# Running the first expert blocks of a decoder layer beside the end of its last attention batch

### What does this kernel compute?

```python
x = layernorm(x + attn(x, Wq, Wk, Wv, Wo, gamma, beta))
x = layernorm(x + xattn(x, ctx, Wq, Wk, Wv, Wo, bo))       # 8 heads of 64, softmax over 1601 keys
x = layernorm(x + ffn(x, gate_w, w1, w2, w3))

def ffn(xf):                                               # xf: 2048 tokens x 256
    probs = softmax(xf @ gate_w.T)
    weights, idx = top_k(probs, 2)
    weights = weights / weights.sum(-1)
    out = (silu(xf @ w1[e].T) * (xf @ w3[e].T)) @ w2[e].T  # for the two chosen e of each token
    return sum over k of out[idx[k]] * weights[k]
```

### What was edited?

The plan is made twice. After the third batch is routed, the counts of three batches give the first 17 blocks (`EARLY`), full ones only; after the last batch, the counts of four batches give the other 23 entries (`REST`), 22 of which are run. The third batch's routing and scatters move to earlier tiles (`LAST_ROUTING`), and the first three blocks are read within the last pair. The steps that stood in `EPILOGUE` are placed within the first eleven blocks (`FINISH`). The weights w1 and w3 are loaded when the last pair begins, w2 after the last scores; buffers are laid out anew for that. In the last pair the sums of the last four tiles are made by TensorE and not by GpSimd. In every pair the values of tile 11 are issued together with those of tile 12. The diff, cut to its core:

```diff
+EARLY = TOP * (B - 1) * T // P - (E - 1)
+REST = NBT - EARLY
...
+        LAST_ROUTING = {(1, 6): [("ft", 0)], (1, 9): [("ft", 1)], (1, 10): [("gate",), ("choose", 0)],
+                        (1, 11): [("choose", 1)], (1, 12): [("choose", 2)], (2, 0): [("choose", 3), ("choose", 4)],
+                        (2, 1): [("choose", 5)], (2, 2): [("expo",), ("choose", 6)], (2, 4): [("choose", 7)],
+                        (2, 6): [("ranks",), ("settle", 0)], (2, 7): [("settle", 1)], (2, 8): [("settle", 2)],
+                        (2, 9): [("counts",), ("plan", 0), ("settle", 3)], (2, 10): [("settle", 4)], (2, 11): [("settle", 5)],
+                        (2, 12): [("plan", 1)], (3, 0): [("plan", 2), ("scatter", 0)], (3, 1): [("plan", 3), ("scatter", 1)],
+                        (3, 2): [("scatter", 2)], (3, 3): [("plan", 4), ("scatter", 3)], (3, 4): [("plan", 5)],
+                        (3, 5): [("plan", 6)], (3, 6): [("plan", 7)], (3, 10): [("load", 0), ("load", 1), ("load", 2)]}
+        q3 = PAIRS - 1
+        FINISH = {(0, 1): [("total", q3), ("hout", q3, 0)], (1, 0): [("hout", q3, 1)], (1, 1): [("omul", q3)], (2, 0): [("osplit", q3)],
+                  (3, 0): [("wo", q3, 0)], (3, 1): [("wo", q3, 1)], (4, 0): [("stats",), ("rsqrt",)], (4, 1): [("norm",)],
+                  (5, 0): [("ft", 0)], (5, 1): [("ft", 1)], (6, 0): [("gate",)] + [("choose", n) for n in range(3)],
+                  (6, 1): [("expo",)] + [("choose", n) for n in range(3, 8)], (7, 0): [("ranks",), ("settle", 0)],
+                  (7, 1): [("counts",), ("plan", 0), ("settle", 1), ("settle", 2)], (8, 0): [("settle", n) for n in range(3, 6)],
+                  (8, 1): [("scatter", 0), ("scatter", 1), ("plan", 1), ("plan", 2), ("plan", 3)],
+                  (9, 0): [("scatter", 2), ("scatter", 3), ("plan", 4), ("plan", 5)], (9, 1): [("plan", 6), ("plan", 7)],
+                  (10, 0): [("plan", 8), ("plan", 9)], (10, 1): [("plan", 10)]}
...
+        BY_PE = 4
+        def last_sums(b, p, t):
+            return b == B - 1 and p == PAIRS - 1 and t >= NL - BY_PE
...
-            sp.wait_ge(x2_ok, NT * B + 1)
+            sp.wait_ge(misc_mm, misc(B - 1, ("mrow", PAIRS - 1)) + 1)
...
+            sp.wait_ge(st_mm, U * B)
+            load_down(0)
...
-                        if j >= 1:
+                        if j >= 1 and not last_sums(b, p, j):
                             add(b, p, j)
...
+            for j in range(NBLK):
+                for s in FINISH.get((j, 0), []):
+                    step(B - 1, s)
+                if j >= 1:
+                    results_out(j - 1)
+                for s in FINISH.get((j, 1), []):
+                    step(B - 1, s)
...
+            def block_in(j):
+                if j == 0:
+                    act.wait_ge(tab_ok, 1)
+                    act.wait_ge(sc_ok, 16 * TOP * (B - 1) * NT)
+                if j == EARLY:
+                    act.wait_ge(tab_ok, 2)
+                    act.wait_ge(sc_ok, 16 * TOP * B * NT)
...
+            def plan(b, n):
+                late = b == B - 1
+                cols = slice(EARLY, NBT) if late else slice(0, EARLY)
...
+                if n == 3:
+                    rt(dve.tensor_reduce(incl[:, :], upto_n[:, :, :], AX, ALU.add))
+                    if not late:
+                        settled()
+                        rt(dve.tensor_scalar(incl[:, :], incl[:, :], float(EARLY), None, ALU.min))
...
+                if kind == "counts":
+                    pe.wait_ge(taken_ok, 2 * b + 2)
+                    for e in range(b + 1):
+                        mm = pe.matmul(bank(7, E), ones[:, :], tally[:, e, :], start=(e == 0), stop=(e == b))
...
+                if last_sums(b, p, j):
+                    pe.wait_ge(misc_ok, misc(b, ("total", p)))
+                    for half, rows in heads(p):
+                        pe.matmul(PS[rows, 7, :], sum64[0:LROWS[j], :], PX[0:LROWS[j], u % NP, half, :], start=(j == NL - BY_PE), stop=False)
...
-                        if u >= 1:
+                        if j == 0 and u >= 1:
+                            values_t(b, u - 2)
                             values_t(b, u - 1)
-                        elif not first:
+                        elif j == 0 and not first:
+                            values_t(b - 1, U - 2)
                             values_t(b - 1, U - 1)
+                        elif 1 <= j < NL - 1:
+                            values_t(b, u - 1)
...
                 up(j, 0, e)
                 if j >= 1:
                     hidden_turn(j - 1)
+                for s in FINISH.get((j, 0), []):
+                    step(B - 1, s)
                 up(j, 1, e)
                 if j + 1 < NBLK:
                     block_turn(j + 1)
                 if j >= 1:
                     down(j - 1, last_e)
+                for s in FINISH.get((j, 1), []):
+                    step(B - 1, s)
```

More of the change, by code:

```diff
@@ L62, in decoder_layer @@
         bet = keep("bet", [P, SF])
-        bo_t = keep("bo_t", [P, D])
         neg_half = keep("neg_half", [P, NT])
@@ L74, in decoder_layer @@
         sx = stage_buffers(both)
+        WOh, WOl = sx("WOh", [P, PAIRS, D], f32r), sx("WOl", [P, PAIRS, D], f32r)
+        bo_t = sx("bo_t", [P, D])
         WQh, WQl = sx("WQh", [P, KC, INNER], f32r), sx("WQl", [P, KC, INNER], f32r)
@@ L95, in decoder_layer @@
         g_t = ss("g_t", [P, 2, 32])
+        Vn = ss("Vn", [P, NT, D])
+        raw = ss("raw", [P, 4, 1024])
+        feat = ss("feat", [P, NT, 2 * D])
         QX = ss("QX", [P, NT, SH, 4, SF], f32r)
@@ L111, in decoder_layer @@
         sxx = stage_buffers(xs_)
+        c_raw = sxx("c_raw", [P, 2, 2, BW])
+        c_tmp = sxx("c_tmp", [P, BW], f32r)
+        Ch = sxx("Ch", [P, L], f32r)
+        Cl = sxx("Cl", [P, L], f32r)
+        Cc = sxx("Cc", [P, L], f32r)
+        x1_h, x1_l = sxx("x1_h", [P, KC, T], f32r), sxx("x1_l", [P, KC, T], f32r)
+        mxp = sxx("mxp", [P, 2, 2, NT, NB])
+        mx = sxx("mx", [P, 2, NT, P], f32r)
+        unit = sxx("unit", [P, P], f32r)
         first = ExitStack()
@@ L142, in decoder_layer @@
         xs = TR[:, :, :].rearrange("p a t -> p (a t)").rearrange("p (i d) -> p i d", d=D)
-        O = sxx("O", [P, T])
+        O = O_raw
         OHL = sxx("OHL", [P, 2, T], f32r)
@@ L151, in decoder_layer @@
         lower, upto = sxx("lower", [P, E, E]), sxx("upto", [P, E, E])
-        ramp = sxx("ramp", [P, 5, P], i32)
+        ramp = sxx("ramp", [P, 3, P], i32)
         region = sxx("region", [P, NT, E])
@@ L169, in decoder_layer @@
         wsum, wrec = sxx("wsum", [P, NT]), sxx("wrec", [P, NT])
+        count, spare = sxx("count", [P, E]), sxx("spare", [P, E])
+        filled = sxx("filled", [P, E, P // E])
+        nblk, begun = sxx("nblk", [P, E]), sxx("begun", [P, E])
+        upto_n = sxx("upto_n", [P, E, E])
+        incl = sxx("incl", [P, E])
+        past, past_n = sxx("past", [P, REST, E]), sxx("past_n", [P, REST, E])
+        own_e = sxx("own_e", [P, REST, E])
+        e_raw, excl, limit = (sxx(n, [P, REST]) for n in ("e_raw", "excl", "limit"))
+        within, row_f = sxx("within", [P, REST]), sxx("row_f", [P, REST])
+        e_f, void = sxx("e_f", [P, NBT]), sxx("void", [P, NBT])
+        table = sxx("table", [P, 2, NBT], i32)
+        XB = sxx("XB", [P, 3, RW])
+        goal_f = sxx("goal_f", [P, NBT])
+        goal_u = sxx("goal_u", [P, NBT], u32)
+        share = sxx("share", [P, NBT, 2])
         xs_.close()
@@ L175, in decoder_layer @@
         sf = stage_buffers(fs)
+        sf("under_w13", [P, 2 * PAIRS * D])
         W13 = sf("W13", [P, E, 2, KC, FF])
[L177 to L195, removed]
+        sf("under_px", [P, 1024 + 4096])
         gl = sf("gl", [P, 2, FF])
@@ L206, in decoder_layer @@
         ln_r2 = sf("ln_r2", [P, 2, NT])
-        yl = sf("yl", [P, B, NT, TOP * D])
+        sf("under_w2", [P, 2048])
+        W2 = sf("W2", [P, E, FC, D])
+        fs.close()
+        ts = ExitStack()
+        stl = stage_buffers(ts)
+        stl("under_yl", [P, 2 * PAIRS * D])
+        yl = stl("yl", [P, B, NT, TOP * D])
+        ts.close()
         XG = nc.dram_tensor("XG", (E * SLOTS_E, RW), f32, kind="Internal").ap()
         Y = nc.dram_tensor("Y", (B * T * TOP, D), f32, kind="Internal").ap()
-        fs.close()
         def bank(k, n=512, rows=P):
@@ L272, in decoder_layer @@
         ld_e, w_ok = [sem(f"ld_e{k}") for k in range(2)], sem("w_ok")
+        ld_d, w2_ok = [sem(f"ld_d{k}") for k in range(2)], sem("w2_ok")
         iota_ok, low_ok, tok_ok = sem("iota_ok"), sem("low_ok"), sem("tok_ok")
         rt_sh, rt_ex, route = (sem(n) for n in ("rt_sh", "rt_ex", "route"))
-        taken_ok, ct_mm, slot_ok, sc_ok, tab_ok = (sem(n) for n in ("taken_ok", "ct_mm", "slot_ok", "sc_ok", "tab_ok"))
+        taken_ok, slot_ok, sc_ok, tab_ok = (sem(n) for n in ("taken_ok", "slot_ok", "sc_ok", "tab_ok"))
         xb_in = [sem(f"xb_in{k}") for k in range(3)]
@@ L337, in early @@
             if not first:
```

(151 more changed lines are left out.)

38 lines of the change are left out of this document (9 added, 29 removed).

### What did one profiled run look like?

The page is one execution under the profiler, slowest core; times in us unless marked ns, Lnnn a source line. Parts: engine busy times, 40 slices in busy tenths (PEclk is TensorE's granted clock), DMA queues, the critical chain, the costliest instruction groups (busy, mean ns, idle before and its releaser), DMA issues.

```text
span 1434.5 us, 19521 instructions
## 1 busy us (share of the span) xinstructions
PE 1224.5 (85%) x6450; PEld 703.8 (49%) x6450; DVE 760.1 (53%) x1401; ACT 587.5 (41%) x1015; POOL 686.3 (48%) x601
## 2 busy tenths in 40 slices
PE   4488888875899999999999999999996439999990
PEld 3255455543455555555545555555552316666660
DVE  6575848556336674465755557645553323333325
ACT  2365555652344454344544445444443012222222
POOL 0033333342358775577785767866679111111112
PEclk8698878895899999999999999999999569999996
DMA  5590000010000010000100000000000461111104
GB/s 180 174 315 19 1 1 0 0 47 24 0 1 1 0 47 1 1 1 1 47 30 1 1 1 24 23 8 1 0 1 23 172 235 43 43 45 44 44 29 176
DMA packets 33128, 64.77 MB, mean 45 GB/s; under 512 B 4349, under 2 KB 22526, under 8 KB 32768
## 3 DMA queue, kind: packets, MB, share of 16 engines
q1 hardware_dynamic: 23328, 32.41, 6.9%
q10 hardware_dynamic: 6304, 22.76, 5.0%
q0 software_dynamic: 3408, 8.46, 1.6%
HBM read 53.06 MB, written 28.51 MB: 57 GB/s over the span
## 4 chain that ended last, share of the span: by engine, by line
PE 69%; DVE 17%; issue 6%; ACT 4%; DMA 2%; POOL 1%; ACTq 1%; DVEq 0%; SPq 0%; POOLq 0%
PE PS L1645 15%; PE PS L1656 11%; PE PS L1712 10%; PE PS L1552 9%; PE PS L1729 5%; DVE mxp L1269 3%; PE PS L1565 3%; PE PS L225 2%; PE PS L1459 2%; PE PS L1448 2%; PE PS L1469 2%; PE PS L227 2%; PE PS L226 2%; PE PS L1721 1%; PE PS L1626 1%
## 5 line engine op out<-in xcount | busy, mean ns | idle before, releaser
L625 POOL TENSOR_TENSOR acc<-acc,PX 128x1024 f32<-128x1024 f32 (+1 forms) x176 | 419.5, 2383 | 122.2 <-ACT PX L866 115.3
L866 ACT ACTIVATE PX<-PS 128x1024 f32<-128x1024 f32 (+1 forms) x208 | 213.1, 1025 | 267.9 <-PE PS L1645 263.1
L1269 DVE TENSOR_REDUCE mxp<-PS 128x2 f32<-128x804 f32 x256 | 241.8, 988 | 131.7 <-PE PS L1565 131.1
L1656 PE MATMUL PS<-PX,V 128*64 128x512 f32 (+1 forms) x832 | 223.2, 616 | 1.2 <-ACT O_raw L824 1.2
L561 POOL TENSOR_SCALAR_AFFINE_SELECT A<-A 128x128 f32<-128x128 f32 x256 | 87.7, 355 | 215.9 <-ACT A L762 213.8
L1712 PE MATMUL PS<-W,XBT 128*128 x312 | 148.8, 600 | 1.3 <-ACT XBT L908 1.3
L676 POOL DMA_INDIRECT Y<-yb,goal_u x39 | 38.4, 984 | 207.9 <-DVE yb L1371 207.9
L762 ACT ACTIVATE A<-PS 128x512 f32<-128x512 f32 (+3 forms) x256 | 99.4, 437 | 92.7 <-PE PS L1459 85.4
L1645 PEld LDWEIGHTS PS<-QH,KH 64*128 64x128 f32 (+1 forms) x416 | 38.1, 180 | 152.1 <-issue 94.7
L1459 PE MATMUL PS<-qT,kT 128*128 128x512 f32 (+3 forms) x256 | 87.4, 416 | 25.9 <-ACT A L762 20.7
L1645 PE MATMUL PS<-QH,KH 64*128 64x512 f32 (+1 forms) x416 | 103.8, 495 | 1.2 <-ACT MR L851 0.7
(11 more groups left out here) (264 smaller groups left out, 2123.2 us busy)
## 6 DMA issues: line engine op xcount, KB each, us to landing
W<-in_w SPq DMA_DIRECT2D x24, 512.0 KB
XB<-XG ACTq DMA_DIRECT2D x39, 130.0 KB, 2.1
yl<-Y SPq DMA_DIRECT2D x8, 512.0 KB, 6.7
X<-in_x SPq DMA_DIRECT2D x1, 2048.0 KB, 11.8
out<-X SPq DMA_DIRECT2D x8, 256.0 KB, 2.1
xt_raw<-in_xt SPq DMA_DIRECT2D x3, 512.0 KB, 4.2
c_raw<-in_ctxt SPq DMA_DIRECT2D x6, 200.0 KB, 2.4
c_raw<-in_ctxt SPq DMA_DIRECT2D x12, 100.0 KB, 2.5
```

The source lines that it names most:

```text
L625: ins = pool.tensor_tensor(sums[0:r], sums[0:r], PX[0:r, (NL * p + t) % NP, :, :], ALU.add)
L866: act.activation(PX[0:r, u % NP, :, :], PS[0:r, score_buffer(u):score_buffer(u) + 2, :], ACT.Exp, scale=XD ** -0.5)\
L1269: dve.tensor_reduce(mxp[:, p % 2, :, v % NT, v // NT:v // NT + 1].rearrange("p a o -> p (a o)"), PS[:, k:k + 2, 0:BW], AX, ALU.max)\
L1656: mm = pe.matmul(PS[rows, 4, :], V[0:LROWS[j], j, P * p + XD * half:P * p + XD * half + XD], PX[0:LROWS[j], u % NP, half, :], start=(j == ...
```

### How fast was the old version?

| what | us |
| --- | --- |
| median of three runs | 1440.73 |
| lowest and highest run | 1436.18 and 1441.02 |
| the profiled execution | 1436.64 |
| its span | 1434.5 |
| TensorE busy (share of the span) | 1224.5 (85%) |
| GpSimd busy | 686.3 (48%) |
| VectorE busy | 760.1 (53%) |
| ScalarE busy | 587.5 (41%) |
| last values of cross-attention end | 1100.7 |
| first expert product | 1169.5 |
| last expert product ends | 1400.6 |

### Did it help?

Run time went down by 2.9%.

The changed kernel takes 1397.31 us (median of four runs, 1395.73 to 1398.59) against 1440.08 us before (1436.18 to 1441.02): a ratio of 0.9708, 95% interval 0.9686 to 0.9729, or 42.8 us less. The prediction was 1391 us with a range of 1377 to 1410. The profiled executions differ by less, since the one before was among its fastest (1436.64) and the one after among its slowest (1398.59): their spans are 1434.5 and 1396.6 us, 37.9 us apart.

A forecast was written before the change was run, and what follows sets the result against it. The prediction took the kernel as bound first by a chain, then by TensorE. Terms: 69 - 7 - 4 - 4 - 8 - 2 + 3 = 47 us, rounded to 50; 1440.7 - 50 = 1391 us, range 1377 to 1410.

The forecast's parts named there:

- The gap: Between attention's last values and the first expert product: TensorE's 69 us of idling can go, filled with block work.
- first fill: At the start of the blocks: the first fill gives back 2 us of the gain.
- The expert stage: The full 231 us of 39 blocks: block work stays, with finishing work and waits added and the cold start returned.
- finishing work: TensorE's finishing work, now between blocks: costs about 7 us at full clock.
- in-order waits: Between blocks, TensorE waits on normalisation, choice of experts and ranks: a few of 2 to 3 us, 8 us in all.
- the cold start: First expert block: 5.82 us where two later products take 1.72 each; about 3 us returned.
- The way to a slower kernel: Some twenty finishing steps each stall TensorE about 4 us, 80 us in all, giving about 1455 us; chance of slower 0.04.
- The end of cross-attention: Last pair and the routing before it: some 4 us lost there, plus about 4 us for TensorE's eight sums.
- the last pair and the denser routing before it: GpSimd's eight scatters move ahead of its additions, which hardly keep pace with the exponentials: some 4 us lost.
- the eight sums that TensorE makes: In the last pair, eight TensorE sums replace four GpSimd additions: cost about 4 us.
- the plan's own idle time: Reason given for rounding the 47 us gain up to 50: this idle time vanishes too.

The follow-up runs named there:

- serial finish: Changed kernel with all finishing steps put in one place instead of spread over the blocks: 1424.54 us with early weights, 1426.5 us with late weights.
- the five variants: Five follow-up edits of the changed kernel: finishing steps in one place 1424.54 us (late weights 1426.5, blocks read last 1436.67), later scatters 1397.22, no sums on TensorE 1393.64.

### Why was the prediction right in its mechanism and somewhat too low?

**The main cause.** Between the last copy of the attention's output and the first expert product lay 68.75 us in the kernel before, and TensorE was busy for only 16.53 of them, with finishing steps. In the changed kernel 1.84 us are left, because blocks of the first three batches stand there and the steps lie between them. Two more kernels divide the gain. With the finishing steps in a row and the first blocks read only after the last batch's scatters, but the weights early, the time was 1436.7 us, practically that of before (1438.0 in the runs beside it). With the first blocks read ahead and the steps in a row behind block 0's first product it was 1424.5. With the steps also spread over the blocks, which is the change, it was 1397.3. So spreading the steps is worth 27.2 us, and taking scatter, landing and read out of the chain 12.1 us.

The profiles agree. From the copy of the third pair's output to the end of the execution the four kernels took 318.7 us (the change), 345.8 (steps in a row), 358.5 (blocks read last too) and 362.4 us (before), which is 27.1, 12.7 and 3.9 us apart.

The early weights by themselves are worth little while the steps stand in a row: with late weights the serial finish took 1426.5 us, 2.0 us more, and 5 us more in the profiles by the same count. The spread kernel with late weights can't exist in this form, since its first block wants weights before the last batch is normalised; it was not tried.

**The gap: right.** The prediction said that the 69 us can go and that 2 us of first fill come back. The profile has 68.75 us and 1.84 us.

**The expert stage: right in sum, with luck in its terms.** The prediction put 7 us of finishing work and 8 us of in-order waits between the blocks, less 3 us for the cold start, 12 us in all. The stage grew from 231.1 to 242.9 us, 11.8 us. Windows of it, before and under it changed:

```profile
core 0: us, PE busy (x) PEld busy (x) DVE busy (x) ACT busy (x) POOL busy (x), PEclk, DMA share, GB/s
1169.52:1400.60 231.08, 229.66 (x856) 141.06 (x856) 72.29 (x266) 57.21 (x117) 37.40 (x38) 0.99 0.13 40
```

```profile
1119.93:1362.84 242.91, 237.62 (x918) 147.62 (x918) 89.37 (x324) 62.38 (x124) 48.65 (x49) 0.99 0.19 55
```

So TensorE was busy 8.0 us longer and idle 3.9 us longer (5.3 against 1.4). Its waits in the changed kernel (line, who ended them, us in total, times, longest):

```profile
PE PS L1688 <- DVE taken L1259: 1.8, 1, 1.8
PE PS L1672 <- DVE X L1201: 1.5, 1, 1.5
PE PS L1819 <- DVE hm L1451: 1.0, 1, 1.0
PE PS L1828 <- ACT hT L971: 0.8, 1, 0.8
PE PS L1810 <- ACT XBT L958: 0.7, 1, 0.7
PE PS L1810 <- issue: 0.3, 1, 0.3
```

The fifth lies just ahead of the first product, and the fourth, at the very end, is there in the kernel before too. The other four came with the steps and make 4.6 us, where the prediction had 8. The way to a slower kernel, a wait of 4 us at each of some twenty steps, is not seen: the longest is 1.8 us. (By the prediction's own terms that way gives about 1466 us, with 80 us of waits in place of 8, and not the 1455 stated.) The block order leaves enough work between a step and the next one that needs it.

The steps' own products are about 8 us and not 7. The kernel before shows as much: beside the 10.20 us at half clock from 1132 to 1169 us, TensorE was busy 6.33 us at half clock from 1111 to 1132, which makes 8.3 us at full clock. The warm start of block 0 gives back 2.1 us, 3.69 us for its eight products where the kernel before took 5.82. And one cost had no term. Behind the longest wait and fourteen small products of the ranks, one expert product ran at a granted clock of 0.56, most of it at the lower of the two levels, 1.2 GHz, and took 3.46 us and not 1.88. Eight more, 2.1 less and 1.6 more make 7.5 of the 8.0 us. TensorE's timeline there, and the window of that product:

```profile
1171.39 0.38 PE L1688 MATMUL PS<-taken,upper 128*128 128x32 f32 x2 [1.76 <-DVE taken L1259]
1171.61 0.81 PE L1690 MATMUL PS<-taken,ones 128*128 128x24 f32 x6
1172.28 1.05 PE L1692 MATMUL PS<-tally,ones 128*128 128x32 f32 x6
1173.14 3.46 PE L1810 MATMUL PS<-W,XBT 128*128 x4
```

```profile
1173.20:1176.60 3.40, 3.40 (x7) 1.48 (x7) 0.19 (x1) 0.00 (x0) 0.00 (x0) 0.56 0.00 0
```

**The end of cross-attention: the step that failed.** The prediction put 4 us on the last pair and the denser routing before it, and 4 us on the eight sums that TensorE makes. The copy of the last output came 17.3 us later than before, 1118.09 against 1100.77. The term of the last pair and the routing was mis-sized:

- From the copy of the third pair's output to the end of TensorE's products for the last pair, the time grew from 28.6 to 41.0 us, by 12.4. (From copy to copy it is 11.5, since the last sum lies behind the last values.) The sums are about 3.4 us of it, four times 0.86 us, close to what was forecast; without them the first expert product came 2.1 us sooner. The scatters are 8.9 us: GpSimd issues eight of them in twos ahead of and between its first additions, so the split of the third pair's output comes late and TensorE, in order, waits 5.84 us for it, in front of values and scores that then run without a wait. With the scatters moved back behind the additions that wait was gone, and the stretch took 32.1 us. The weight load beside the pair is not the cause, for with late weights the stretch took 41.6 us.
- By the end of the third pair the changed kernel was 5.9 us late. Of this, 2.2 us arose between the first pair of the first batch and there; the five variants, with all but the same code up to there, show 2.3 to 4.1 us against the same single profile of before. The remaining 3.6 us lie ahead of any cross-attention output and are -0.5 to 2.6 us in those variants, so much of it is a difference between executions. What part the new buffer layout has was not tried.

So what was forecast as 4 us is some 11 to 13. Shortening the last pair alone would not have helped: with the scatters moved back the time was 1397.2 us, the same, because TensorE then waited 9.21 us for the first block's rows, which can't be read before the scatters land. GpSimd's line of additions and scatters sets the start of the blocks in both kernels.

**The sum, the rounding and some luck.** The measured terms, 68.75 less 1.84, 11.8 and 17.3, make 37.8 us, and the two profiled spans differ by 37.9. The prediction's terms make 47, 9 us too much for these two executions, but only 4.2 us too much for the medians, which differ by 42.8; the forecast owes part of its nearness to that. The sum was raised to 50 for "the plan's own idle time", which lies inside the 69 us already: this step was wrong. Unraised, it would have given 1393.7 us, 3.6 us under the measured time.

### What carries over to other kernels?

When a serial chain of small steps holds the busiest engine idle, look for work that needs only part of the chain's input: here three batches' counts fix 17 blocks, and the chain's steps then cost TensorE 4.6 us of waits, where it had been idle for most of 69 us. Take the reads of that work off the chain too; here that was over a quarter of the gain. A relief that was meant for a total at the end (additions moved from GpSimd to TensorE) may no longer be needed once other work lies in front of it: here the kernel was no slower without it. Steps moved earlier on an in-order engine delay what stood behind them, so count that engine's line and not only the busiest one's.

### What did the runs show of the hardware?

A scatter from GpSimd and the read behind it took longer beside a large load. In the kernel before, with the weights loading at 377 GB/s from 1132 to 1169 us, the last scatter landed 6.06 us after its issue began and the block's read took 5.28 us. In the kernel with the steps in a row, the blocks read last and the weights there already, the same two took 2.43 and 2.13 us. The Trainium skill, page "DMA: Bandwidth & Descriptors", section "Issuing engines are not separate DMA queues", says that transfers started by the scalar, sync or gpsimd engine run on the same 16 DMA engines and interleave; the two chains agree with it.

GpSimd's addition of 1024 float32 columns took 2.38 us in the median (2.34 to 2.64), a little more than a tile's scores and values on TensorE in the last pair (2.31 us from tile to tile, 1107.15 to 1109.46), so it was the slower of the two there. The Trainium skill, page "GPSIMD Engine Reference", section "3.1 Elementwise — side-by-side cycle accounting", gives 4497 ns for an add of 2048 elements; half of that, an estimate of 2.25 us, is 0.13 us under the trace's median.
